# Placing sixteen pieces of weight preparation in the first pairs of a fused token, mixer and expert kernel

### What is the reference?

```python
pooled = x.reshape(Bb, Cc, n, K, n, K).sum(axis=(3, 5))
h = einsum('bcij,ce->bije', pooled, channel_weights)   # then text appended
h = h + mixer(layernorm(h))
...
g = silu(einsum('bsd,edh->bseh', x, w_gate))           # 8 experts, top 2 of them per token
u = einsum('bsd,edh->bseh', x, w_up)
expert_out = einsum('bseh,ehd->bsed', g * u, w_down)
routed = einsum('bse,bsed->bsd', dense_g, expert_out)
shared = silu(x @ ws_gate) * (x @ ws_up) @ ws_down
return alpha * shared + (1.0 - alpha) * routed
```

### What was edited?

The 16 pieces keep their order and their instructions. `PIECE_AT` puts four pieces into the poolings of each of the pairs 1, 2, 3 and 4, five chunks apart in pairs 1 to 3 and four apart in pair 4; before, pair 1 had four, pair 2 none, and pairs 3 and 4 six each. `HI_ORDER` gives the high parts new places on ScalarE to match.

```diff
 HI_ORDER = (
-    "poolev:1@0 inev:0:0@0 mixAhi:1@0 csilu:0:0@0 silu:3@0 gtanh:1@0 poolev:1@2 silu:10@0 mlpChi:0@1 "
-    "inev:1:1@2 silu:3@1 gtanh:1@1 yzev:1:1@2 poolev:1@3 silu:10@1 mixAhi:1@3 "
+    "norm:0@0 mixAhi:0@0 mixAhi:1@0 poolev:0@1 yzev:0:1@0 yzev:1:1@0 mixAhi:1@1 poolev:0@2 csilu:1:0@1 "
+    "yzev:1:1@1 mixAhi:1@2 inev:1:0@2 silu:3@1 yzev:1:1@2 mixChi:0@3 mixAhi:1@3 "
 )
...
-        PIECE_AT = [(1, 4), (1, 8), (1, 12), (1, 16)] + [(3, c) for c in (1, 4, 8, 11, 15, 18)] + [(4, c) for c in (1, 3, 6, 8, 11, 13)]
+        PIECE_AT = [(1, c) for c in (2, 7, 12, 17)] + [(q, c) for q in (2, 3) for c in (2, 7, 12, 17)] + [(4, c) for c in (1, 5, 9, 13)]
```

### What does the profiler show before the change?

One profiled execution on the slowest core, in us unless ns is written; L12 is line 12 of the kernel. 1 busy time (PEld: TensorE's weight loads), 2 busy tenths in 40 slices (PEclk: granted clock), 3 DMA queues, 4 the chain that ended last, 5 costly groups with the idle time before them and its releaser, 6 DMA issues.

```text
span 2585.2 us, 51781 instructions
## 1 busy us (share of the span) xinstructions
PE 2349.5 (91%) x15899; PEld 2217.1 (86%) x15899; DVE 2179.8 (84%) x7361; ACT 1393.5 (54%) x3381; POOL 1414.6 (55%) x1471
## 2 busy tenths in 40 slices
PE   3586999999999999999999999999999999997673
PEld 2475889999999999999999999999999999996662
DVE  4786999999999999999999999999999999873341
ACT  0453556665665566665556566556666555643441
POOL 1132335555566566655555655656666555665465
PEclk9688999999999999999999999999999999998785
DMA  5445556666666666666666666666666665446761
GB/s 170 131 132 180 173 173 173 172 165 180 183 162 173 179 171 179 169 183 176 176 173 168 173 185 168 170 178 174 175 183 167 180 174 134 111 117 167 189 178 31
DMA packets 349432, 426.36 MB, mean 165 GB/s; under 512 B 58737, under 2 KB 313282, under 8 KB 335590
## 3 DMA queue, kind: packets, MB, share of 16 engines
q1 hardware_dynamic: 256604, 355.15, 43.0%
q0 software_dynamic: 86688, 65.95, 16.4%
q10 hardware_dynamic: 5866, 1.95, 0.3%
HBM read 330.99 MB, written 96.11 MB: 165 GB/s over the span
## 4 chain that ended last, share of the span: by engine, by line
PE 45%; DVE 30%; issue 10%; DMA 6%; POOL 4%; ACT 2%; SPq 1%; ACTq 1%; DVEq 0%; POOLq 0%
PE gu L1493 16%; PE misc L1493 13%; PE acc L1493 12%; DVE pooled L1089 4%; DMA out_dram<-y,idx 4%; DVE conv L1118 3%; DVE hid L1281 3%; POOL out_dram L800 2%; DVE res L1287 2%; PE misc L1515 2%; POOL out_dram L763 2%; PE misc L1595 2%; DVE stats L1099 2%; DVE gsc L1223 1%; DMA ring<-in_x_dram 1%
## 5 line engine op out<-in xcount | busy, mean ns | idle before, releaser
L763 POOL DMA_INDIRECT out_dram<-y,idx x360 | 587.5, 1632 | 174.8 <-issue 107.2
L748 POOL DMA_INDIRECT expert_rows<-xnf,pos x384 | 386.1, 1006 | 176.4 <-issue 114.4
L1493 PE MATMUL acc<-dnw,hid 128*108 128x192 f32 x2304 | 442.2, 330 | 0.0
L725 POOL TENSOR_TENSOR rstd<-rstd,power 108x3 f32<-108x3 f32 x128 | 142.8, 1116 | 536.0 <-DVE negm L1107 536.0
L1089 DVE TENSOR_REDUCE pooled<-ring 128x28 f32<-128x448 f32 x672 | 396.1, 610 | 37.9 <-DMA ring<-in_x_dram 36.5
L1493 PEld LDWEIGHTS acc<-dnw,hid 128*108 128x108 f32 x2304 | 368.0, 174 | 6.4
L1118 DVE SCALAR_TENSOR_TENSOR conv<-xin,taps,conv 128x324 f32<-128x324 f32 x576 | 323.7, 562 | 15.6
L1493 PE MATMUL gu<-mlpA_hi,upA_hi 128*128 128x324 f32 x768 | 285.2, 371 | 0.1
L1493 PE MATMUL misc<-actw,conv 128*108 128x224 f32 x1152 | 244.6, 358 | 5.3 <-ACT conv L897 3.6
L1493 PE MATMUL gu<-mlpC,upC_lo 128*128 128x324 f32 x768 | 240.2, 313 | 0.0
L1493 PE MATMUL gu<-mlpA_hi,upA_lo 128*128 128x324 f32 x768 | 239.7, 312 | 0.0
(11 more groups left out here) (291 smaller groups left out, 6288.6 us busy)
## 6 DMA issues: line engine op xcount, KB each, us to landing
ring<-in_x_dram SPq DMA_DIRECT2D x1344, 112.0 KB
wb<-expert_weights SPq DMA_DIRECT2D x105, 1152.0 KB, 6.4
rows<-expert_rows SPq DMA_DIRECT2D x93, 330.8 KB
out_dram<-res SPq DMA_DIRECT2D x64, 243.0 KB
out_dram<-y,idx POOLq DMA_INDIRECT x420
expert_rows<-xnf,pos POOLq DMA_INDIRECT x384, 3.3
expert_weights<-wb SPq DMA_DIRECT2D x8, 768.0 KB, 8.4
h<-in_txt_dram SPq DMA_DIRECT2D x64, 81.0 KB
```

The lines of the kernel that those rows point to most:

```text
L725: pool.tensor_tensor(rstd[0:TM, k, :], rstd[0:TM, k, :], power[0:TM, :], ALU.pow).then_inc(chain_sem, 1)
L748: pool.indirect_dma_start(xs[:, :], bass.IndirectOffsetOnAxis(ap=pos[0:TM, q.z, b, 3 * r + m:3 * r + m + 1], axis=0), xnf[0:TM, q.z, b, m, ...
L763: pool.indirect_dma_start(out_rows, bass.IndirectOffsetOnAxis(ap=idx[0:TM, j.z, n, t:t + 1], axis=0), y[0:TM, p, t, :], None, compute_op=A ...
L1493: return nc.tensor.matmul(dst, w, m, start=start, stop=stop)
```

### How long did it take before?

| what | value |
|---|---|
| median of 3 runs | 2584.5 us |
| profiled execution | 2586.9 us |
| its span in the trace | 2585.2 us |
| TensorE busy | 2349.5 us (91%) |
| VectorE busy | 2179.8 us (84%) |
| ScalarE busy | 1393.5 us (54%) |
| GpSimd busy | 1414.6 us (55%) |

### What did the forecast say?

TensorE and VectorE together bound steady running; the change acts in the ramp, before about 300 us, where both idle. Gains of 11 and some 4 us, less about 3, give 12: 2584.5 - 12 = 2572.5 us, range 2558 to 2585.

### What happened to the run time?

Change in run time: -0.54%.

The changed kernel takes 2570.3 us (median of four runs, 2567.91 to 2572.26); the kernel before took 2584.26 us beside it. The ratio is 0.9946, with a 95% interval from 0.9934 to 0.9958: 14.0 us or 0.54% faster.

What follows compares the result with a forecast made beforehand.

Steps and rivals of the forecast that it cites:

- The place and size of the hole: Between 200 and 250 us TensorE works 31.40 of 50 us; filled to its neighbours' level, it gains about 11 us.
- Some 4 us behind the hole: From 250 to 300 us TensorE is busy 41.80 us against 45.73 later; some 4 us gained there.
- What made the hole: Pair 4's six pieces follow too closely; ScalarE waits 20.8 us over down-projection pieces for stores, 12.5 us in one go.
- The prediction's other remark: Pair 2's memory moves only 120 to 132 GB/s, against 192 GB/s in the hole, so four pieces go there.
- About 3 us for competition in pair 2: Pieces moved into pair 2 compete with its chunk loads; about 3 us set against the gain.
- the loss that the prediction priced at more than the gain: Between 92 and 112 us, pieces ahead of chunk loads delay pooling and first scan; about 2592 us; slower had chance 0.15.
- The steady middle: In steady running, 450 to 550 us, TensorE is busy 98.64 and VectorE 94.73 of 100 us; no work moved there.

### Why the prediction came true, and where its reason did not hold

The prediction was 2572.5 us, with a range from 2558 to 2585; the kernel took 2570.3 us, 14.0 us less than before where 12 were forecast.

**The main cause of the outcome.** The change thins out the pieces of weight preparation in pairs 3 and 4 from six to four each, and puts four into pair 2, which had none. With that, the stretch from the routing of pair 1 to that of pair 2 (the step that chooses the experts, once per image) takes 65.5 us instead of 81.3. TensorE does nearly the same work in it, 57.1 us busy instead of 57.6, so 15.3 of the 15.8 us were idle time. That the density of pieces there makes the idle time, and not the long wait of ScalarE alone, follows from four runs. With four pieces taken out of pair 3 to pair 2, and pair 4 as crowded as before, the kernel took 2574.4 us, 9.7 us less than before, although ScalarE still waited 18.5 us for stores. With the six pieces of pair 4 only set wider apart it took 2576.8 us, 7.3 us less, with 15.3 us of such waits. With the same wide places and the transfers issued one place sooner, so that ScalarE's wait fell from 15.3 to 2.6 us, it took 2579.7 us, no less, and VectorE waited 13.9 us for image chunks. And with the transfers of the old places issued sooner from piece 8 on, it took 2582.0 us, 1.8 us less than before.

**The place and size of the hole: right.** The prediction put the gain between 200 and 250 us, at 11 us, from TensorE's busy time beside that of the neighbouring stretches. TensorE gained 12.9 us there (44.34 instead of 31.40).

**Some 4 us behind the hole: right in size.** The prediction took 250 to 300 us, where TensorE was busy for 41.80 us. It is now busy for 44.99 us, 3.2 us more. Both terms together were forecast at 15 us; TensorE gained 16.1 us from 200 to 300 us, and by the routing of pair 2 the kernel was 15.8 us ahead.

**What made the hole: the step that failed.** The prediction named ScalarE's waits for the store of the piece three earlier, 20.8 us in all and 12.5 us of it in one go, made by six pieces that follow one another too closely in pair 4. Those waits were real and went from 20.8 us to 0.8. (Of the further waits that it added for the gate and up pieces, the one of 3.8 us was for a load and not for a store.) But they are not the price of the hole: with 18.5 us of them left, a kernel with a thinner pair 3 gained 9.7 us, and with all but 2.6 us of them gone, one with wider places in pair 4 gained no more than 5.1 us. Issuing the store ahead of the loads changed nothing (ratio 1.0001), because the load came just as late. The prediction's other remark, that pair 2 had room in its 120 to 132 GB/s, fits the 9.7 us better. It is not the whole reason either, as the wider pair 4 gained 7.3 us with pair 2 left empty.

**About 3 us for competition in pair 2: right for a while, then paid back.** VectorE's waits for image chunks from 80 to 150 us rose as the prediction feared, from 12.9 to 19.1 us (in total, times, longest; first the kernel before, then the changed one):

```profile
DVE pooled L1089 <- DMA ring<-in_x_dram: 12.9, 7, 5.6
```

```profile
DVE pooled L1089 <- DMA ring<-in_x_dram: 19.1, 9, 5.7
```

The routing of pair 0 came 3.7 us later. By the routing of pair 1 the two kernels were level (212.42 and 212.40 us). The stretch between the two is shorter the fewer pieces pair 3 has: 65.8 us with six, 62.1 with four in the changed kernel, 58.6 with two where pair 4 was left as crowded as before. So the loss that the prediction priced at more than the gain, with a time of about 2592 us, did begin, but did not last.

**The steady middle: right.** Nearly nothing was won or lost in it: the lead was 19.7 us at pair 4 and 19.4 us at pair 31.

**What was not forecast.** In the profiles the stretch from the routing of pair 2 to that of pair 4 shrank too, from 130.25 to 126.3 us. In it the same 815 matmuls kept TensorE busy for 123.0 us at a granted clock of 0.97 and for 119.5 us at 1.00. Four kernels with the pieces at their old places show 126.3 to 126.4 us too, so this does not need the change. And 2.0 us of the lead were lost behind the routing of pair 31. That the sum of 12 us came so near 14.0 is therefore in part luck: the hole and what lies behind it gave 1 us more than forecast, the 3 us were paid back, and what was lost at the end had no term.

**What stays open.** What it is in dense pieces that costs the time is not separated: the bytes, the issues on SyncE's queue, or the places of the pieces' steps on ScalarE and VectorE, which the change moves along with the transfers. No kernel moved those steps alone. The transfers moved alone, in five kernels, took between 1.8 us less and 5.8 us more than the kernel before beside them. Neither simple measure of the traffic puts the kernels in order. From 212 to 287 us, with its stores issued by ScalarE, a kernel moved 176 GB/s and gained nothing (2583.2 us, ratio 0.9997), and the changed one moved 183. Added up from the rows of SyncE's queue, issues fill about 0.91 of that stretch in the kernel before and 0.78 in the changed one, but 0.96 with pair 4 set wider, which was 7.3 us faster. Nor do the two partial gains say how much each end gives alone, as they overlap: 9.7 and 7.3 us make more than 14.0.

### What carries over to other kernels?

A wait that names one transfer is a clue, not yet a price: look at the whole queue around it and at what else is due at the same time, before taking the wait as the gain. When once-only work shares a queue and engines with a stream, try spreading it over more iterations: here, four pieces in each of four pairs took 14.0 us less than four, six and six in three. Issued sooner, with the pieces' places left as they were, the transfers gained at most 1.8 us. Compare two traces by the start of one repeated instruction per iteration: this showed in which segment the time was won, and that 3.9 us of the lead did not need the change. Read the end as well: one kernel, with its transfers issued sooner from piece 8 on, was 8.6 us ahead at pair 31, but its profiled execution ended only 1.4 us ahead, and what it lost at the end is not explained.

### What did the runs show of the hardware?

The time that an issue takes on SyncE is not a property of the transfer. The same store took 2.11 us to issue behind the four loads of a piece and 0.44 us ahead of them, and the four chunk loads behind it went from 3.06 to 5.31 us; on ScalarE's queue such a store took 0.34 us. So a long issue time in these traces marked a place behind other issues, and not a dear transfer.

A lower granted clock shows in the busy time of TensorE over the same instructions: 815 matmuls took 123.0 us at 0.97 and 119.5 us at 1.00.
